# Two-layer transformer on eight cores: in layer 0, part of the softmax guard moves from ScalarE's bias column into a TensorE product

## The edit

In layer 0, the unmasked slots with an odd tile of keys (12 of the 24 of a head pair) get one more product per head: ones on the streamed side, and on the other a matrix that holds minus the guard's constant in one row and zeros elsewhere. It is accumulated on the scores. Their exponential takes a bias of 0.0. VectorE prepares the matrix once for each head pair, in three instructions where there was one, and rounds the constant to bf16 for all slots. The planner's costs are changed to suit: the scores of such a slot count twice, and its exponential 90 ns less. Layer 1 keeps its code.

```diff
+        self.shifted = {i for i, s in enumerate(self.slots)
+                        if causal and s[4] < 0 and s[2] % 2}
...
+        shift = int(i in p.shifted)
+        self.t += int(p.UNIT * w) * (1 + shift)
...
-        self.act_t = start + int(170 + 830 * w)
-        self.exp_end[i] = start + int(290 + 830 * w)
+        self.act_t = start + int(170 + 830 * w) - 90 * shift
+        self.exp_end[i] = start + int(290 + 830 * w) - 90 * shift
...
-        self.allowed[hp] = at + 210
-        return at + 150
+        took = 700 if self.p.causal else 150
+        self.allowed[hp] = at + took + 60
+        return at + took
...
-                start=True, stop=r < 0, tile_position=(64 * h, 0)))
+                start=True, stop=r < 0 and i not in plan.shifted,
+                tile_position=(64 * h, 0)))
+        if i in plan.shifted:
+            pe.wait_ge(self.t_ng[L], s, hp)
+            for h in range(2):
+                rows = slice(64 * h, 64 * h + 64)
+                ins = pe.go(pe.e.matmul(
+                    self.bank(2 * sl + h),
+                    self.shift[rows, (hp % 2) * 128:(hp % 2) * 128 + 128],
+                    self.ones[rows].unsqueeze(1).to_broadcast([64, 4, 128]),
+                    start=False, stop=True, tile_position=(64 * h, 0)))
...
+            bias = self.negc[:, hp % 2:hp % 2 + 1]
             ac.go(ac.e.activation(at[:, :, c0:512], src, AF.Exp,
-                                  bias=self.negc[:, hp % 2:hp % 2 + 1],
+                                  bias=0.0 if i in plan.shifted else bias,
                                   scale=1.0)).then_inc(self.t_ex[L].sem)
...
-        dv.go(dv.e.tensor_scalar(self.negc[:, hp % 2:hp % 2 + 1], v, -1.0,
-                                 None, ALU.mult)).then_inc(self.t_ng[L].sem)
+        negc = self.negc[:, hp % 2:hp % 2 + 1]
+        if L:
+            dv.go(dv.e.tensor_scalar(negc, v, -1.0, None, ALU.mult)
+                  ).then_inc(self.t_ng[L].sem)
+            return
+        negb = self.negb[:, hp % 2:hp % 2 + 1]
+        n = dv.own(dv.e.tensor_scalar(negb, v, -1.0, None, ALU.mult))
+        dv.after(n)
+        n = dv.own(dv.e.tensor_copy(negc, negb))
+        dv.after(n)
+        dv.wait_ge(self.d_auxb, 0, 0)
+        dv.go(dv.e.tensor_scalar(self.shift[:, (hp % 2) * 128:(hp % 2) * 128 + 128],
+                                 self.row_64, negc, None, ALU.mult)
+              ).then_inc(self.t_ng[L].sem)
```

More of the change, by code:

```diff
@@ L43, in _aux_arrays @@
     mask_q = np.where(k[:, :64] < j, f(NEG), f(0))
-    aux_b = np.concatenate([ident, ones, mask_a, mask_b, mask_q], 1)
+    row_64 = np.broadcast_to(p[:, None] % 64 == 0, (128, 128)).astype(f)
+    aux_b = np.concatenate([ident, ones, mask_a, mask_b, mask_q, row_64], 1)
     tok = np.arange(S)
@@ L50 @@
 AUXF_W = 128 + 248 + 128 + 4 + 4
-AUXB_W = 576
+AUXB_W = 704
 def _kpack(w):
@@ L325, in scores @@
         w = self.width(i)
-        self.t += int(p.UNIT * w)
+        shift = int(i in p.shifted)
+        self.t += int(p.UNIT * w) * (1 + shift)
         end = self.t - int(p.UNIT * w) + self.latency(w)
@@ L361, in score_ready @@
             return None
-        return max(self.exp_end[i - 2], self.out_of_bank[("q", hp, 3)]) + p.SEEN
+        at = max(self.exp_end[i - 2], self.out_of_bank[("q", hp, 3)])
+        if i in p.shifted:
+            at = max(at, self.allowed[hp])
+        return at + p.SEEN
     def ctx_ready(self, sign):
@@ L621, in __init__ @@
         self.negc = a("negc", [128, 2], F32).ap()
+        self.negb = a("negb", [128, 2], BF16).ap()
+        self.shift = a("shift", [128, 256], BF16).ap()
         self.z8 = a("z8", [128, 16], F32).ap()
@@ L640, in __init__ @@
         self.mask_q = self.auxb[:, 512:576]
+        self.row_64 = self.auxb[:, 576:704]
         self.d = {k: nc.dram_tensor(k, v, F32, kind="ExternalInput").ap()
```

## What the kernel has to compute

```python
def _L0_attn_ref(x, W_dq, W_uq, W_dkv, W_uk, W_uv, W_o):
    c_q = x @ W_dq
    Q = (c_q @ W_uq).reshape(Bx, Sx, N_HEADS, D_K)       # 16 heads of 64
    c_kv = x @ W_dkv
    K = (c_kv @ W_uk).reshape(Bx, Sx, N_HEADS, D_K)
    V = (c_kv @ W_uv).reshape(Bx, Sx, N_HEADS, D_K)
    scores = jnp.einsum('bqhd,bkhd->bhqk', Q, K) / math.sqrt(D_K)
    causal = jnp.tril(jnp.ones((Sx, Sx), dtype=bool))
    scores = jnp.where(causal, scores, -jnp.inf)
    attn = jax.nn.softmax(scores, axis=-1)
    out = jnp.einsum('bhqk,bkhd->bqhd', attn, V).reshape(Bx, Sx, N_HEADS * D_K)
    return out @ W_o

# x: (16, 2048, 1024)
x = x + _L0_attn_ref(_layernorm(x), ...)   # layer 0, causal
x = x + _L0_ffn_ref(_layernorm(x), ...)    # 8 experts with a gate
x = x + _L1_attn_ref(_layernorm(x), ...)   # layer 1, not causal
x = x + _L1_ffn_ref(_layernorm(x), ...)
```

## The kernel as it stood

| | |
|---|---|
| time, median of 3 | 3414.17 us (3412.78 to 3429.75) |
| the profiled execution's own time | 3427.38 us |
| its span (core 2; the cores 3402.7 to 3425.8 us) | 3425.8 us |
| PE busy | 3090.4 us, 90% |
| ACT busy | 1915.0 us, 56% |
| DVE busy | 1781.8 us, 52% |
| L1572 (exponential) | 1664 instructions, 1613.4 us |
| L1121 (scores) | 3328 instructions, 619.4 us |
| PE's weight load (PEld) at L1121 waiting for ACT L1572, 150 to 390 us | 45.7 us in 129 waits |
| chain that ended last, whole span | PE 71%, DVE 13%, ACT 8%, DMA 4%, issue 4% |

### Profiler output for the unedited kernel

One profiled execution on the slowest core, in us unless ns is written; L12 is line 12 of the kernel. 1 busy time (PEld: TensorE's weight loads), 2 busy tenths in 40 slices (PEclk: granted clock), 3 DMA queues, 4 the chain that ended last, 5 costly groups with the idle time before them and its releaser, 6 DMA issues.

```text
span 3425.8 us, 58152 instructions; the slowest of 8 cores (3402.7 to 3425.8 us)
## 1 busy us (share of the span) xinstructions
PE 3090.4 (90%) x24238; PEld 1413.0 (41%) x24380; DVE 1781.8 (52%) x3276; ACT 1915.0 (56%) x2327; POOL 56.7 (2%) x91
## 2 busy tenths in 40 slices
PE   6999979999989999979759999799999899999796
PEld 2333444444444444433323333444444444444333
DVE  5566496544644433326556655954446444333265
ACT  3899561000249999972139995600002599999711
POOL 0000000000000000000000000000000000000000
PEclk8899989999999999999879999899999999999898
DMA  6011015320001101033370110243100001110334
GB/s 159 24 27 33 24 26 99 54 41 1 1 15 27 35 22 31 20 63 71 96 187 24 32 32 19 44 80 70 25 1 1 18 23 37 31 23 17 62 71 129
DMA packets 80187, 153.79 MB, mean 45 GB/s; under 512 B 45330, under 2 KB 45458, under 8 KB 76084
## 3 DMA queue, kind: packets, MB, share of 16 engines
q0 software_dynamic: 10608, 78.80, 13.3%
q1 hardware_dynamic: 69316, 71.28, 7.1%
HBM read 209.94 MB, written 17.30 MB: 66 GB/s over the span
## 4 chain that ended last, share of the span: by engine, by line
PE 71%; DVE 13%; ACT 8%; DMA 4%; issue 4%; SPq 0%; DVEq 0%; ACTq 0%; POOLq 0%
PE ps L1279 23%; PE ps L1160 17%; PE ps L1100 11%; PE ps L1121 8%; ACT pool L1572 6%; PE ps L1069 4%; PE ps L1368 2%; PE ps L980 2%; DVE pool L1860 2%; DMA z<-pool 1%; DMA pool<-w_l1o 1%; ACT pool L1611 1%; DMA xres<-x 1%; DVE xres L1912 1%; DVE xres L2230 1%
## 5 line engine op out<-in xcount | busy, mean ns | idle before, releaser
L1572 ACT ACTIVATE pool<-ps,negc 128x1024 bf16<-128x1024 f32 (+3 forms) x1664 | 1613.4, 1093 | 112.4 <-PE ps L1121 93.6
L1160 PE MATMUL ps<-pool 64*128 64x512 bf16 (+2 forms) x6656 | 1000.5, 369 | 34.0 <-DVE pool L1860 14.6
L1279 PE MATMUL ps<-pool 128*128 128x512 bf16 x3994 | 900.0, 382 | 17.7 <-DVE xres L2010 11.5
L1100 PE MATMUL ps<-pool 64*128 64x256 bf16 (+1 forms) x5312 | 640.9, 333 | 42.9 <-DMA pool<-w_l1o 34.5
L1121 PE MATMUL ps<-pool 64*128 64x512 bf16 (+3 forms) x3328 | 619.4, 371 | 35.4 <-ACT pool L1572 31.2
L1279 PEld LDWEIGHTS ps<-pool 128*128 128x128 bf16 x4096 | 396.6, 98 | 501.9 <-issue 24.8
L2010 DVE SCALAR_TENSOR_TENSOR xres<-ps,w,xres 128x512 f32<-128x512 f32 x512 | 378.6, 749 | 386.5 <-PE ps L1279 386.4
L1160 PEld LDWEIGHTS ps<-pool 64*128 64x128 bf16 x6656 | 307.7, 95 | 417.5 <-PE ps L1160 132.5
L1512 ACT ACTIVATE lnv<-mv,cst 128x2 f32<-128x2 f32 x48 | 14.4, 300 | 692.4 <-DVE mv L1715 692.4
L1100 PEld LDWEIGHTS ps<-pool 64*128 64x128 bf16 x5312 | 255.8, 95 | 277.7 <-issue 43.6
L1860 DVE COPY pool<-ps 128x1024 f32<-128x1024 f32 x128 | 156.5, 1223 | 236.8 <-PE ps L1160 234.4
(11 more groups left out here) (181 smaller groups left out, 1935.1 us busy)
## 6 DMA issues: line engine op xcount, KB each, us to landing
pool<-row_sums SPq DMA_DIRECT2D x256, 128.0 KB, 2.9
pool<-w_exp POOLq DMA_DIRECT2D x16, 2048.0 KB, 16.3
xres<-x SPq DMA_DIRECT2D x16, 1024.0 KB, 11.0
out<-xres SPq DMA_DIRECT2D x16, 1024.0 KB, 7.1
pool<-w_l1qk POOLq DMA_DIRECT2D x16, 512.0 KB, 6.0
pool<-w_l0o POOLq DMA_DIRECT2D x2, 2048.0 KB, 16.4
z<-pool SPq DMA_DIRECT2D x256, 2.0 KB, 1.8
pool<-w_l1v POOLq DMA_DIRECT2D x8, 512.0 KB, 6.8
```

The source lines that it names most:

```text
L1100: ins = pe.go(pe.e.matmul(out, lhsT, rhs, start=j % (2 * m) == 0, stop=j % (2 * m) == 2 * m - 1, tile_position=(64 * half, 0)))
L1160: ins = pe.go(pe.e.matmul(self.bank(4 + h, w, c0), self.pl(self.vbuf(pair) + kt * VT + (hp % 2) * 192 + h * 64, 128, 64 * q, 64 * q + 64), ...
L1279: ins = pe.go(pe.e.matmul(self.bank(b), self.pl(P1 + c * 2048 + t * 128, 128), self.pl(self.EXPERT_AT[ex] + c * 1024 + nh * 512, 512), sta ...
L1572: ac.go(ac.e.activation(at[:, :, c0:512], src, AF.Exp, bias=self.negc[:, hp % 2:hp % 2 + 1], scale=1.0)).then_inc(self.t_ex[L].sem)
```

## Forecast, written ahead of the run

ScalarE was taken to bound most of layer 0's attention, PE the first sequence's start and each sequence's last head pair. The terms -11 + 4 + 8 + 4 gave +5 us, 3419 us, range 3400 to 3445.

## On the chip

Change in run time: +0.6%.

The changed kernel takes 1.006 of the time before, 95% interval 1.0044 to 1.0077: slower, by about 20 us. Measured side by side, its median is 3443.5 us against 3421.7 us over 32 executions each; both medians hold executions in which one die ran disturbed, which the ratio leaves out. The profiled execution took 3437.78 us, its slowest core (core 0) 3436.2 us.

The account below looks back on a forecast made before the run.

Parts of the forecast that it names:

- What bounds the kernel: Most of layer 0's attention: ScalarE sets the pace, ACT busy 35.78 of 36.60 us per head pair, PE 33.65.
- The price of the column: Layer 0's 192 exponentials without bias column: 86 ns each, 1.0 us per head pair, 16.5 us if nothing interferes.
- The price of the products: 192 added pairs on PE in layer 0: 0.22 us each, 2.6 us per head pair, 42 us in all.
- PE's slack: PE's waits for exponentials before scores, about 7 us per ScalarE-paced head pair, falling to about 3.4 us.
- the charge of 0.4 us: Some scores come late in ScalarE-paced head pairs of layer 0: 0.4 us each, 4 us in all.
- about 11 of the 16 head pairs: Layer 0's head pairs that go by ScalarE: gain 1.0 us each, 11 us, less 4 us for late scores.
- The start: First sequence's start, paced by PE at clock 0.81: some 2.4 head pairs pay 3.2 us each, 8 us.
- The last head pairs: Each sequence's last head pair, paced by PE: the two pay about 2 us each, 4 us.
- The way to the other side: Products hidden in PE's waits nearly everywhere; ScalarE keeps its 16.5 us, less 2 us at the start: 3400 us.

## Looking back

### Why the prediction came out as it did

**The main cause.** The changed kernel is slower by 0.6% because its planner, given new costs, laid down an order of work in layer 0's attention in which ScalarE stands still. The price of VectorE's guard (preparing the constant that keeps a head pair's exponentials from overflowing) decides it: 700 ns instead of 150. With this number alone put back, and the instructions unchanged, the kernel took 0.9987 of the time before (0.9976 to 0.9998) instead of 1.006. The changed kernel's order with none of the new work in it took 1.011 (1.009 to 1.013). In that order VectorE copies a finished context block only after it has evicted and squared projections; 16 context products then run in a burst ahead of the next scores, and ScalarE stands still for 2.04 us in each steady head pair (one of the later pairs of a sequence, which repeat almost alike). A second stop of 5.73 us at the end of the first pair comes from the late guard of the second. That the late copy makes the burst is read from the timelines; no run changed the place of the copy alone.

Keeping the order before would not have saved the change either: all the new work (products, exponentials without a bias column, the longer guard) in it took 1.0042 (1.0025 to 1.006), hardly less than 1.006. There the 192 pairs of products cost 26 us, more than the 11.6 us that the missing bias column gives there (0.9966 with the column gone and no products). The gain needs an order made for the products, with the context block copied in time.

The planner decides greedily, step by step, and a more honest price (the three instructions took 0.64 us, from 123.78 to 124.42 us on core 0) tips it into another repeating pattern. Its own model said so: run by itself it gives 304.2 us per sequence for the order before, 314.1 for the changed one and 303.7 with the one number put back. The guard's price does this only together with the scores that count twice: at 700 ns with all other costs as before the model gives 304.2 us again. With the other costs new, 200 ns still gives 303.7 us and 300 ns gives 313.8. Why it tips at just this point was not traced.

**The size.** The prediction was 3419 us, +5, most likely within 0.5%. Measured was +20 us. The time lay within the stated range of 3400 to 3445 us, and slower by over 0.5% had been given 0.29. That it lay there is owed to the width of the range and in part to luck: what lengthened the time, ScalarE's stops by the order, was in no term of the sum.

**What bounds the kernel: right.** The prediction held that ScalarE sets the pace of the steady part. With the bias column gone and no products, in the order before, the steady pair fell from 36.6 to 35.8 us and the kernel to 0.9966.

**The price of the column: right, nearly.** The prediction had 86 ns and 1.0 us for each head pair. The instruction became 94 ns shorter; of the 1.0 us, 0.8 us reached the pair, and 11.6 us the kernel (0.0034 of the 3417 us that the kernel before took in the same series). The Trainium skill (ScalarE: Activation LUTs, What ACT_TABLE_LOAD costs) states about 93 ns for each pointer operand of an ACTIVATE; this trace agrees, with 94 ns.

**The price of the products: too low.** The prediction charged 0.22 us for each pair of products on TensorE, and 16 us in all at the end: 0.4 us for each ScalarE-paced head pair, 8 us at the start and 4 us for the two last head pairs. In the order before, which is the one it reckoned with, the products cost 26 us in all, and the steady pair took 37.4 us with them and 35.8 us without: 1.6 us where 0.4 had been charged. So the steady pair became 0.8 us longer than before, not 0.6 us shorter. The 0.4 us came from "PE's slack" of 7 us for each head pair. That slack, 45.7 us, is waiting of the weight loads (PEld); the matmuls themselves waited for an exponential far less in the same 240 us (us in total, times, longest):

```profile
PE ps L1121 <- ACT pool L1572: 9.1, 21, 0.6
```

PE was idle for only 2.95 us of a steady pair (36.60 - 33.65), and the products need 2.6 us. This fits the loss, and the loss itself was read in the traces: the scores come a little late again and again, and the exponentials of a steady pair overlap by 2.7 us in place of 4.1. It is no fixed limit of TensorE, though: with the guard's old price in the planner, the pair with the same products takes 35.8 us like the one without.

**The steps that failed.** The first is the charge of 0.4 us just named: 1.6 us in the order that it was meant for. The second stands above it: the sum for "about 11 of the 16 head pairs", -11 us and +4 us, took the order of the work as given and only its durations as changed (gain of 1.0 us and charge of 0.4 us for each). The diff changes the planner's costs as well, and the planner then gives another order. In the changed kernel the steady pair became 0.75 us longer instead of 0.6 us shorter; the third and fourth of the first sequence became 2 and up to 4.5 us longer.

**The start.** The prediction charged 8 us because PE ran at clock 0.81 there. It read this on the slowest core before. Only cores 2 and 3 had that clock in the profiled execution, in the first sequence alone; the other six ran at full clock but for stretches of 3.4 or 6.8 us. After, no core had it, and yet the first pair was some 3 us longer than on those six, for the late guard of the second.

**The last head pairs.** The prediction charged 2 us for each. With the products in the order before they became 1.8 us longer (36.0 to 37.8 us), close to that; in the changed kernel they became 1.0 us shorter (34.95 us), again by the order.

**The way to the other side** that it named, products hidden in PE's waits and the whole gain kept at 3400 us, is about what the changed kernel with the guard's old price in the planner does in the steady part. The first head pair's stop, some 3 us in each sequence, takes back part of the gain, and 4 us are left (0.0013 of 3417 us).

### What to carry to other kernels

Where a planner or a cost table lays down the order, a change of its numbers is a change of the kernel: time the new order with the old work and the new work in the old order before judging the work itself. Run the planner's own model on both sides of the diff; here it gave 9.9 us more per sequence, and 8.8 and 9.4 us were measured. But the model knows only the costs that it is given: it rates the order before at 304.2 us with the old costs, and the new work made that order 8 and 6 us longer. A wait of weight loads is not idle time of the matmuls: before charging new products to an engine's slack, subtract its busy time from the stretch. When an engine that sets the pace stands still while the work behind it waits in one queue, look for what was placed ahead of it (here an eviction ahead of a bank's copy), not for the engine that is named as releaser.

### What the runs showed of the hardware

- A bias column costs an exponential 94 ns of its duration (92 ns by the exponentials with and without one in the changed kernel itself, 1121 and 1029 ns from 150 to 390 us) but about 80 ns of its pace: back to back, starts stand 0.99 us apart behind one with a column and 0.91 us behind one without (303.78 to 304.77 us, and 302.87 to 303.78 us, core 0 after).
- The same exponentials take more busy time when they wait briefly for scores, because their overlap is lost: a steady head pair's ACT work was 35.99 us busy in the order before with products and 34.96 us without them. The durations of its 40 exponentials added up to 38.5 and 38.9 us, and neighbours overlapped by 2.7 and 4.1 us.
- A stop can cost twice. In the stop at the end of the first head pair TensorE was idle for 3.17 us, its granted clock fell to 0.50 of full (1.2 GHz), and the first products of the next pair ran at that clock. With the new work in the order before, which has no such stop, no core's clock fell there. The Trainium skill (TensorE: Matmul & The Clock Gate, What's actually happening) gives 1.2 GHz as the idle state; the window with PEclk 0.50 agrees.
